# DLRM interaction tower: five Gram chunks and 21 direct products instead of six and 3, with contiguous picks and copies

## The edit

- 20 Gram slots and five chunks instead of 24 and six: six features and the dense row have no slot, and their 21 products are made directly by VectorE for each tile, written to two column blocks, and transposed in two transposes. The 21st lies in the second to last chunk. They depend on fetch groups 0 (now four rows) and 1 (now two).
- The direct products of the next tile stand behind the second bank copy of VectorE instead of ahead of the first.
- Samples are in one order in `feat_T` and in another in `pairs`; the host reorders ids and the dense rows. A pick now writes 16 adjacent samples; before they lay four apart.
- Copies to `feat_T` have the features as their innermost dimension, so that they write those of a group side by side and read PSUM with a stride; the two features of a one-hot phase are copied in one instruction. ScalarE's copies of the dense rows and of the direct products change the order of samples.

```diff
--- before.py
+++ after.py
@@ -14,7 +14,7 @@
 Q = 32
 NSPARSE = 26
 NF = NSPARSE + 1
-NDIRECT = 3
+NDIRECT = 7
 NSLOT = NF - NDIRECT
 GS = 4
 GH = 2
@@ -25,13 +25,14 @@
 
 
 ONEHOT_FEATURES = (9, 10, 14, 16, 17, 18, 20, 22, 25)
-FEATURE_AT = (0, 1, 2, 3, 4, 5, 6, 7, 8, 11, 12, 13, 15, 19, 21, 23, *ONEHOT_FEATURES, 24, 26)
+DIRECT_FEATURES = (15, 19, 21, 23, 24, 26)
+FEATURE_AT = (0, 1, 2, 3, 4, 5, 6, 7, 8, 11, 12, 13, *ONEHOT_FEATURES, *DIRECT_FEATURES)
 ONEHOT_AT = tuple(FEATURE_AT.index(f) for f in ONEHOT_FEATURES)
 PHASES = ((0,), (1, 2), (3, 4), (5, 6), (7, 8))
 HALF = 2
 
 
-FETCH_GROUPS = ((25, 26), (12, 13, 14, 15), (8, 9, 10, 11), (1, 2, 3), (4, 5), (6, 7))
+FETCH_GROUPS = ((21, 22, 23, 24), (25, 26), (8, 9, 10, 11), (1, 2, 3), (4, 5), (6, 7))
 
 GROUPS_IN_PHASE = ((), (), (), (), (5,))
 GROUPS_AFTER_PHASE = ((), (0, 1), (2,), (3, 4), ())
@@ -72,8 +73,8 @@
 
 
 def dlrm_tower(nc, dense, dense_t, ids, ids_onehot, tables, tables_onehot, w1, w2, vec, out):
-    batch, _ = ids.shape
-    nt = batch // P
+    nt = dense.shape[1]
+    batch = nt * P
     h1n = w1.shape[2]
     h2n = w2.shape[1]
     m1 = h1n // P
@@ -91,8 +92,8 @@
     n_ring = n_oc + 4
     assert sorted(FEATURE_AT) == list(range(NF)) and NSLOT % 4 == 0
     assert sorted(ONEHOT_AT + FETCHED) == list(range(1, NF)) and batch == 512
-    assert all(n in FETCH_GROUPS[0] for n in DIRECT[1:])
-    assert n_direct <= 4 * PADS and m2 == 2
+    assert all(n in FETCH_GROUPS[0] + FETCH_GROUPS[1] for n in DIRECT[1:])
+    assert n_direct == 4 * PADS + 1 and m2 == 2
 
     with ExitStack() as ctx:
         def sb(name, shape, dt=F32):
@@ -206,13 +207,14 @@
 
         def copy_group(copy, t, k):
             group = FETCH_GROUPS[k]
-            return copy(feat_T[:, t, :, group[0]:group[-1] + 1].rearrange("d p n -> d n p"),
-                        ps_feat[:, k % 2, 0:len(group), :])
-
-        def copy_onehot(copy, v, e, t0, t1):
-
-            return copy(feat_T[:, t0:t1, :, ONEHOT_AT[PHASES[v][e]]],
-                        ps_onehot[:, v % 2, e, t0 * P:t1 * P].rearrange("d (t p) -> d t p", p=P))
+            return copy(feat_T[:, t, :, group[0]:group[-1] + 1],
+                        ps_feat[:, k % 2, 0:len(group), :].rearrange("d n p -> d p n"))
+
+        def copy_onehot(copy, v, t0, t1):
+
+            n, at = len(PHASES[v]), ONEHOT_AT[PHASES[v][0]]
+            return copy(feat_T[:, t0:t1, :, at:at + n].rearrange("d t p n -> d (t p) n"),
+                        ps_onehot[:, v % 2, 0:n, t0 * P:t1 * P].rearrange("d n b -> d b n"))
 
         def h1_at(t, m):
 
@@ -226,12 +228,20 @@
                 return ps_feat[:, 1, m, :]
             return ps_h2[:, m * P:(m + 1) * P]
 
+        def in_gram_order(columns):
+
+            return columns.rearrange("d (a q g) -> d a g q", q=GB, g=GS)
+
+        def in_pairs_order(columns):
+
+            return columns.rearrange("d (a g q) -> d a g q", q=GB, g=GS)
+
         def pick(copy, u, g, r):
 
             t, a = divmod(u, n_gb)
             src = ps_gram[Q * g:Q * g + NF, buffer_of(u), :, g % GH, r:NSLOT:4].rearrange("j q c -> j c q")
-            p0 = GS * GB * a + g
-            return copy(pairs[Q * r:Q * r + NF, t % 2, :, p0:p0 + GS * (GB - 1) + 1:GS], src)
+            p0 = GB * (GS * a + g)
+            return copy(pairs[Q * r:Q * r + NF, t % 2, :, p0:p0 + GB], src)
 
         block = ctx.enter_context(nc.Block())
 
@@ -251,7 +261,7 @@
                 for c in range(c0, c1):
                     sp.dma_start(w1_sb[:, c, :], w1[:, c, :]).then_inc(w1_in, 16)
 
-            sp.dma_start(idx[:, :], ids.rearrange("(p t) f -> p (t f)", t=nt)).then_inc(idx_in, 16)
+            sp.dma_start(idx[:, :], ids[:, :]).then_inc(idx_in, 16)
             load_ids(0)
             sp.dma_start(stage[:, 0, 0:HALF * P], tables_onehot[0, :, 0:HALF * P]).then_inc(first_half_in, 16)
             sp.dma_start(stage[:, 0, HALF * P:], tables_onehot[0, :, HALF * P:]).then_inc(table_in[0], 16)
@@ -262,7 +272,7 @@
             sp.dma_start(dense_T[:, :, :], dense_t[:, :, :]).then_inc(dense_t_in, 16)
             load_table(3)
             load_ids(3)
-            sp.dma_start(dense_sb[:, :, :], dense.rearrange("(p t) d -> p t d", t=nt)).then_inc(dense_in, 16)
+            sp.dma_start(dense_sb[:, :, :], dense[:, :, :]).then_inc(dense_in, 16)
             load_table(4)
             load_w1(0, 1)
             load_table(5)
@@ -349,7 +359,9 @@
             def transpose_direct(t):
                 pe.wait_ge(direct_ready, n_direct * (t + 1))
                 pe.wait_ge(bank_copied[0], direct_use(t))
-                nc.tensor.transpose(ps_feat[:, 0, 0, :], direct[:, 0, :], ident[:, :]).then_inc(bank_full[0], 1)
+                for e in range(2):
+                    last = nc.tensor.transpose(ps_feat[:, 0, e, :], direct[:, e, :], ident[:, :])
+                last.then_inc(bank_full[0], 1)
 
             def gram(t):
                 if t > 0:
@@ -482,7 +494,8 @@
             def direct_pairs(t, e0, e1):
 
                 if e0 == 0:
-                    dve.wait_ge(rows_in[t][0], 16 * fetched_count(0))
+                    for k in (0, 1):
+                        dve.wait_ge(rows_in[t][k], 16 * fetched_count(k))
                     dve.wait_ge(dense_in, 16)
                 for e in range(e0, e1):
                     i, j = DIRECT_PAIRS[e]
@@ -544,8 +557,6 @@
                         for r in range(4):
                             last = pick(nc.vector.tensor_copy, u, g, r)
                     last.then_inc(pairs_dve, 1)
-                if t + 1 < nt:
-                    direct_pairs(t + 1, 0, n_direct)
                 if 1 <= t < nt - 1:
                     relu_2(t - 1)
                 if t + 1 < nt:
@@ -553,6 +564,7 @@
                     if 1 <= t < nt - 2:
                         copy_y(t - 1)
                     copy_bank0(t + 1, (2,))
+                    direct_pairs(t + 1, 0, n_direct)
                     if t == nt - 2:
                         copy_y(t - 1)
                     copy_bank0(t + 1, (4,))
@@ -588,9 +600,7 @@
 
             def copy_onehot_phase(v):
                 act.wait_ge(onehot_used, n_oc * (v + 1))
-                for e in range(len(PHASES[v])):
-                    last = copy_onehot(nc.scalar.copy, v, e, 0, nt)
-                last.then_inc(onehot_copied, 1)
+                copy_onehot(nc.scalar.copy, v, 0, nt).then_inc(onehot_copied, 1)
 
             def copy_banks(t, groups):
 
@@ -630,21 +640,23 @@
                     copy_banks(0, GROUPS_AFTER_PHASE[v - 1])
                 if v == 2:
                     act.wait_ge(dense_t_in, 16)
-                    nc.scalar.copy(feat_T[:, :, :, 0], dense_T[:, :, :]).then_inc(pad_zero, 1)
+                    nc.scalar.copy(in_gram_order(feat_T[:, :, :, 0].rearrange("d t p -> d (t p)")),
+                                   in_pairs_order(dense_T[:, :, :].rearrange("d t p -> d (t p)"))
+                                   ).then_inc(pad_zero, 1)
 
             v = n_phase - 1
             copy_banks(0, GROUPS_IN_PHASE[v])
             act.wait_ge(onehot_used, n_oc * (v + 1))
             for t0, t1 in ((0, 1), (1, nt)):
-                for e in range(len(PHASES[v])):
-                    last = copy_onehot(nc.scalar.copy, v, e, t0, t1)
-                last.then_inc(onehot_copied, 1)
+                copy_onehot(nc.scalar.copy, v, t0, t1).then_inc(onehot_copied, 1)
             act.wait_ge(vec_in, 16)
             for t in range(nt):
                 for u in range(t * n_gb, (t + 1) * n_gb):
                     if u == t * n_gb:
                         act.wait_ge(bank_full[0], direct_use(t) + 1)
-                        nc.scalar.copy(pairs[:, t % 2, N_CHUNK - 1, :], ps_feat[:, 0, 0, :]
+                        nc.scalar.copy(in_pairs_order(pairs[:, t % 2, N_CHUNK - 1, :]), in_gram_order(ps_feat[:, 0, 0, :]))
+                        nc.scalar.copy(in_pairs_order(pairs[0:Q, t % 2, N_CHUNK - 2, :]),
+                                       in_gram_order(ps_feat[0:Q, 0, 1, :])
                                        ).then_inc(bank_copied[0], 1)
                         act.wait_ge(bank_copied[0], direct_use(t) + 1)
                     act.wait_ge(gram_done, u + 1)
@@ -662,7 +674,7 @@
 
 
 FETCHED_TABLES = [FEATURE_AT[n] - 1 for n in FETCHED]
-INPUTS = ["r_dense_features", "ids"] + [f"tbl_{f}" for f in FETCHED_TABLES] + ["W_top2"]
+INPUTS = [f"tbl_{f}" for f in FETCHED_TABLES] + ["W_top2"]
 
 
 def kernel(**inputs):
@@ -681,8 +693,10 @@
     for name in INPUTS:
         give(name, inputs[name])
 
-    ids = np.asarray(inputs["ids"])
-    ids = ids.reshape(P, -1, NSPARSE)[:, :, [f - 1 for f in ONEHOT_FEATURES]]
+    samples = np.arange(P).reshape(-1, GS, GB).transpose(0, 2, 1).reshape(-1)
+    ids = np.asarray(inputs["ids"]).reshape(P, -1, NSPARSE)[samples]
+    give("ids", ids.reshape(P, -1))
+    ids = ids[:, :, [f - 1 for f in ONEHOT_FEATURES]]
     ids = np.ascontiguousarray(ids.transpose(2, 1, 0)).reshape(1, -1)
```

(6 more changed lines are left out.)

## The program it belongs to

```python
def interaction(dense_features, sparse_features):          # (512, 128), (512, 26, 128)
    combined = jnp.concatenate([dense_features[:, None, :], sparse_features], axis=1)
    interactions = jnp.einsum('bnd,bmd->bnm', combined, combined)
    interactions_flat = interactions[:, _TRIU_I, _TRIU_J]   # 27 * 26 / 2 = 351
    return jnp.concatenate([dense_features, interactions_flat], axis=1)

e = jnp.stack([tbl_0[ids[:, 0]], ..., tbl_25[ids[:, 25]]], axis=1)
z = interaction(r_dense_features, e)
h = jnp.concatenate([z, r_dense_features], axis=1)          # 607 wide
h = jnp.maximum(h @ W_top1 + b_top1, 0.0)                   # 607 x 512
h = jnp.maximum(h @ W_top2 + b_top2, 0.0)                   # 512 x 256
y = h @ W_top3                                              # 256 x 1
```

## Where the time went without the edit

| what | before |
|---|---|
| median of 3 runs | 117.75 us (116.56 to 118.72) |
| profiled execution, its own time | 116.63 us |
| its span, first to last instruction | 114.5 us |
| granted TensorE clock, mean | 0.970 |
| TensorE busy | 100.6 us (88%) |
| VectorE / ScalarE / GpSimd busy | 69.1 / 68.8 / 68.5 us |
| gram of the four tiles starts at | 43.8, 60.7, 76.0, 94.8 us |

### Profiler output for the unedited kernel

One profiled execution on the slowest core, in us unless ns is written; L12 is line 12 of the kernel. 1 busy time (PEld: TensorE's weight loads), 2 busy tenths in 40 slices (PEclk: granted clock), 3 DMA queues, 4 the chain that ended last, 5 costly groups with the idle time before them and its releaser, 6 DMA issues.

```text
span 114.5 us, 2589 instructions
## 1 busy us (share of the span) xinstructions
PE 100.6 (88%) x1038; PEld 89.7 (78%) x1038; DVE 69.1 (60%) x158; ACT 68.8 (60%) x131; POOL 68.5 (60%) x76
## 2 busy tenths in 40 slices
PE   5599999999999997918999989999889888829992
PEld 4357788888888776918999979999789779829981
DVE  5999999997997400795321996407973222970031
ACT  4175999999999906890345973367913612960200
POOL 3787877877777777677777767777776600000000
PEclk9999999999999999995999999999999999995999
DMA  2999998999798112212112211222211100000000
GB/s 57 269 267 397 379 305 277 312 298 359 251 293 276 47 54 64 50 46 64 53 46 62 63 47 46 69 52 52 62 53 46 46 23 6 0 0 6 0 0 1
DMA packets 6748, 13.72 MB, mean 120 GB/s; under 512 B 1937, under 2 KB 2705, under 8 KB 6737
## 3 DMA queue, kind: packets, MB, share of 16 engines
q1 hardware_dynamic: 4560, 9.11, 24.3%
q0 software_dynamic: 2176, 4.46, 13.9%
HBM read 13.56 MB, written 0.00 MB: 118 GB/s over the span
## 4 chain that ended last, share of the span: by engine, by line
PE 70%; ACT 17%; DVE 5%; DMA 3%; issue 2%; SPq 1%; ACTq 0%; DVEq 0%
PE ps_gram L334 30%; PE ps_h L404 20%; ACT pairs L234 14%; PE ps_gram L374 7%; PE ps_feat L346 6%; DVE pairs L234 4%; DMA stage<-in_tables_onehot 3%; PE ps_h L431 3%; PE ps_feat L404 2%; ACT stage L608 1%; PE ps_h L440 1%; PE ps_feat L431 1%; ACT tbl_hi L614 1%; ACT feat_T L214 1%; ACT feat_T L209 1%
## 5 line engine op out<-in xcount | busy, mean ns | idle before, releaser
L303 POOL DMA_INDIRECT rows<-in_tbl,idx x68 | 67.7, 995 | 21.6 <-issue 20.4
L234 DVE COPY pairs<-ps_gram 27x96 f32<-27x96 f32 x64 | 20.7, 323 | 19.6 <-PE ps_gram L374 10.8
L404 PE MATMUL ps_h<-pairs,w_sb 128*128 128x128 f32 x168 | 24.1, 302 | 6.7 <-ACT pairs L234 4.0
L404 PEld LDWEIGHTS ps_h<-pairs,w_sb 128*128 128x128 f32 x168 | 22.6, 215 | 7.4 <-DVE pairs L234 7.4
L234 ACT COPY pairs<-ps_gram 27x96 f32<-27x96 f32 x64 | 20.8, 325 | 4.3 <-PE ps_gram L374 3.5
L209 ACT COPY feat_T<-ps_feat 128x256 f32<-128x256 f32 (+2 forms) x15 | 12.4, 855 | 17.6 <-PE ps_feat L346 17.5
L478 DVE TENSOR_SCALAR onehot<-ids_all,row_of 128x1024 fp32r<-128x1024 int16 (+1 forms) x35 | 22.0, 695 | 0.0
L334 PE MATMUL ps_gram<-onehot,tbl_hi 128*128 128x512 f32 x72 | 19.7, 425 | 1.4 <-ACT tbl_hi L612 1.2
L334 PEld LDWEIGHTS ps_gram<-onehot,tbl_hi 128*128 128x128 f32 x72 | 14.0, 203 | 5.6 <-issue 1.8
L334 PE MATMUL ps_gram<-onehot,tbl_lo 128*128 128x512 f32 x72 | 17.9, 400 | 0.0
L374 PEld LDWEIGHTS ps_gram<-feat_T 128*59 128x59 f32 x512 | 14.5, 134 | 2.6 <-issue 2.5
(11 more groups left out here) (40 smaller groups left out, 56.4 us busy)
## 6 DMA issues: line engine op xcount, KB each, us to landing
stage<-in_tables_onehot SPq DMA_DIRECT2D x8, 512.0 KB, 6.4
w_sb<-in_w_sb SPq DMA_DIRECT2D x8, 256.0 KB, 5.0
rows<-in_tbl,idx POOLq DMA_INDIRECT x68, 2.6
ids_all<-in_ids_onehot SPq DMA_DIRECT2D x4, 256.0 KB, 6.7
w_sb<-in_W_top SPq DMA_DIRECT2D x1, 512.0 KB, 6.1
stage<-in_tables_onehot SPq DMA_DIRECT2D x1, 384.0 KB, 3.7
dense_T<-in_dense_t SPq DMA_DIRECT2D x1, 256.0 KB, 8.0
dense_sb<-in_r_dense_features SPq DMA_DIRECT2D x1, 256.0 KB, 7.1
```

The source lines that it names most:

```text
L234: return copy(pairs[Q * r:Q * r + NF, t % 2, :, p0:p0 + GS * (GB - 1) + 1:GS], src)
L303: pool.indirect_dma_start(rows[:, t % 2, rows_slot(n), :], None, tables[f][:, :], bass.IndirectOffsetOnAxis(ap=idx[:, c:c + 1], axis=0),). ...
L404: last = nc.tensor.matmul(h1_at(t, m), w1_pair[:, c, m * P:(m + 1) * P], pairs[:, t % 2, c, :], start=False, stop=(c == N_CHUNK - 1), skip ...
```

## A guess before measuring

Waits through TensorE and the ScalarE and VectorE picks bound the tile-joining stages, with gathers capping early gains at 1.4 us; then picks 1.5, instructions 0.9 and clock 1.7 take 114.5 to about 109.5, time 112.5 us, range 110.0 to 115.8.

## Measured

Faster: a run takes 4.4% less time than it did.

The changed kernel took 111.85 us (median of 4 runs, 111.15 to 112.45) and the kernel before 117.26 us (4 runs, 116.56 to 118.72): a ratio of 0.956, 95% interval 0.945 to 0.967. In the later jobs the kernel before ran at two levels of mean TensorE clock, and the ratios with an interval given there compare with its fastest runs alone, so that they show smaller gains than the medians of all runs beside them.

A forecast was written before the change was run, and what follows sets the result against it.

The forecast's parts named there:

- mechanism for the last tile: Behind the last gram: faster picks give 1.5 us, eight fewer layer 1 instructions 0.9, the recovered TensorE clock 1.7.
- the cap: GpSimd's untouched gathers, last start 89.94 us, keep the last gram from starting before about 93.4; first three tiles bring 1.4 us.
- what was added from the span to the time: Whole kernel: a span of about 109.5 us was taken to mean a time of about 112.5 us.
- Price of a pick: Picks per tile: 80 elements in runs of 16 take about 241 ns, 1.3 us less per tile on the path.
- The strongest way to the other side: Picks and bank copies: strided PSUM reads cost like strided writes, products delay grams, clock still falls; ends at 118.5 us.
- The clock: Last layer 1: pick wait under 1 us returns most of 1.7 us; about 1.3 at the first tile.
- The products: VectorE, between second and third bank copy: 18 more per tile, 3.9 us, hold the next gram, offsetting tiles 1 and 2.
- The sum: Whole kernel: 1.4 us at most before the last gram, then 1.5, 0.9 and 1.7; 114.5 becomes about 109.5 us.

## Review

### Why the prediction was right

The prediction was 112.5 us within 110.0 to 115.8, and 111.85 us was measured, against 117.26 before. Its mechanism for the last tile held. Two other steps did not: the most that the first three tiles can bring (the cap) came out at nothing, and what was added from the span to the time was too much. The two misses go opposite ways, and that the number is so close is luck in part.

**Main cause.** The layout of samples, and in it the picks. They copied 16 samples to places 16 bytes apart, and now write them side by side. For the same 96 elements VectorE takes 250 ns instead of 323, and with the 80 elements of the changed kernel 232 ns (ScalarE 218 instead of 324). In the last tile, where nothing hides them, layer 1 starts 1.6 us sooner after the gram, and TensorE waits 0.87 us instead of 2.46, so that its clock stays at 2.4 GHz: 20 instructions in 2.50 us, where 24 had taken 4.54, most of them at 1.2 GHz. With the whole layout alone (samples reordered and features copied side by side, old slots, old products) the kernel took 112.33 us against 117.01 (ratio to the fastest runs of the kernel before 0.974, 0.969 to 0.979); with the new slots, chunks and products alone 117.49 at best, and up to 122.94 us. With the order of samples alone it took 114.08 against 117.39, with a ratio of 0.979 whose interval, 0.949 to 1.010, includes 1: that the layout is the cause is shown, and how it divides between picks and bank copies less firmly.

**Price of a pick: right.** A pick of 80 adjacent elements was priced at 241 ns; it took 232 on VectorE and 218 on ScalarE. The 1.04 ns per adjacent element in that price was too high for ScalarE: with the new layout its bank copies of 256 and 512 elements take 380 and 586 ns, 0.80 per element. The strongest way to the other side, that reading PSUM with a stride costs what writing with one does, didn't come: a bank copy that now reads with 512-byte steps and writes runs of four fell from 1052 to 701 ns, and a copy of 128 elements that now reads with 16-byte steps took 274 ns after 291. The Trainium skill, page "SBUF — State Buffer", section "Specifications (TRN2)", says that SBUF wants at least two hits in a 16-byte line and that each cross to a new line costs. The writes agree: some 1.8 ns per element at one element per line, 0.8 (ScalarE) to 1.1 (VectorE) in runs. It gives PSUM lines of 8 bytes there; a penalty for ScalarE's and VectorE's strided reads doesn't show in these copies.

**The clock: right.** The step was that a wait under 1 us keeps the clock and returns 1.7 us. It did: the 4.1 us won behind the last gram are 1.6 us of wait and 2.5 us of shorter layer 1, of which eight fewer instructions make 0.9 and the clock the other 1.6. The kernel before had a mean clock below 1 in every one of its 14 runs of one job (0.985, or 0.966 to 0.971 as in the profile with its two falls; spans 112.9 to 114.8 or 114.8 to 116.2), and the changed kernel kept 1.0 in seven of eight. Ten matmuls of no use in the last wait of the kernel before took 1.9 us off its median (115.13 against 117.01), which is about a third of the whole gain; against its fastest runs alone the ratio is 0.993, with an interval up to 1.000. Whether the clock falls after a given wait is not certain: after the same 2.7 us in the first tile it fell in one profile and not in another. And the changed kernel still has a long wait, for gathered rows at 86 to 89 us: it was 2.00 us in one profile, without a fall, and 2.09 us in another, with one. Seven of eight is thus partly luck. The Trainium skill, "TensorE: Matmul & The Clock Gate", Part 1, calls the number of slow matmuls at the start of a kernel run-variable. Here the falls behind a wait vary in the same way.

**The products: right.** 18 more per tile were priced at 3.9 us and forecast to hold the next gram and to take back nearly all that picks and layer 1 give. The second gram waited 1.58 us for VectorE. From the first gram to the second it took 14.98 us, against 16.84 in the profile of the kernel before, whose clock had fallen in that tile, and 15.38 in the profile with the matmuls of no use in the last tile, whose clock had not: without the clock 0.4 us are won. With the layout alone it took 14.22. With strided picks and bank copies the same products made TensorE wait 2.06 us and run the gram at half the clock (5.23 us instead of 3.67).

**The cap: the step that failed.** The step was that the last gather starts at 89.94 us and allows a last gram at 93.4, up to 1.4 us sooner. The distance between the two held (3.4 us where 3.5 were forecast), and the kernel before with ten matmuls of no use in its last wait, in a profile whose clock never fell, had its last gram at 93.70, 3.7 us behind its last gather. But here the gather started at 91.58 and the gram at 94.99, 0.2 us later than before. Two things were wrong. The start of the last gather was taken as fixed, and it moves from run to run: in two profiles of the changed kernel it was 91.58 and 90.27, in seven profiles of all kernels with 68 gathers it lay between 89.94 and 91.58. Here 0.7 us of the delay was there at the fifth gather, after one that took 2.32 us instead of 1.48, and 1.4 us by the 21st. And the gathers were said to be untouched, but beside the 21 products they take 0.97 to 1.04 us instead of 0.94: from the 21st to the last the chain took 59.2 to 59.5 us in three profiles with 21 products and 59.0 to 59.2 in four with 3. What causes the early delay stays open. The cap doesn't act only at the end either: TensorE waited five times for rows between 69 and 92 us, 5.6 us in all, so the 1.9 us won by the second gram were gone at the last. With four gathers left out, in a run whose gathers were 1.3 us ahead anyway, the last gram came at 93.51 instead of 94.99; there the 21 products held the third gram, and later the copy of the outputs and with it layer 2.

**The sum.** Behind the last gram 1.5 + 0.9 + 1.7 = 4.1 us were forecast, and the spans show 19.7 us before and 15.6 after, 4.1. (The span of 109.5 comes out when the clock is counted at two thirds, 1.1 us.) Ahead of it up to 1.4 us were forecast and -0.2 came, so the profiled span was 110.6 us, 1.1 above the forecast. From span to time the forecast added 3.0 us, the distance of a median from the span of one profile. In the runs of the changed kernel the time is 1.8 to 1.9 us longer than the span, and before it was 2.1 to 2.2. This, and the three faster runs beside the profiled one, bring the median 0.65 us below the forecast. Four of the eight runs of this kernel had spans of 109.2 to 109.5 us, but none of these was profiled, and that their gathers ended sooner is likely and not shown.

**What the slots are worth.** With the layout in place 0.5 to 0.6 us (112.33 with six chunks and 3 products, 111.85 and 111.76 with five and 21), but on different chips and with single runs that overlap (112.15 to 113.36 against 111.03 to 113.58). By the traces it is 1.2 us behind the last gram, half of which the later gathers of that profile hide.

### What to carry to other kernels

Price a strided copy by two sizes of it and one contiguous copy of the same kernel (here 324 ns for 96 and 601 ns for 256 strided elements, 291 ns for 128 adjacent ones): fixed part and slope fell out of three groups of the profile, and gave the new pick within about 10%. Put the run of adjacent elements on the side that is written, and let the PSUM side be strided, if need be by reordering the samples on the host.
A wait of TensorE like those here (2.0 to 2.7 us) cost its length and, behind seven of the ten of them in the profiles, a stretch at half clock, 1.3 to 2.8 us where it fell into one group of instructions; a saving that makes it short is worth both. Before adding up what earlier stages give, look for an engine that is never on the path but paces it, here GpSimd with a gather each 1.25 us: it takes what is won ahead of its last piece. And take its end from more than one profile, as here it moved by as much as the whole term.

### What the runs showed of the hardware

- A write step of 16 bytes cost as much per element as one of 128 bytes: ScalarE's picks of 80 and 96 elements at 16 bytes took 296 and 324 ns, 1.75 ns per element, its bank copies of 256 and 512 at 128 bytes 601 and 1,053 ns, 1.77. Runs of two already help: the one-hot copy of two features took 1,398 ns for 1,024 elements, where two copies of 512 had taken 1,143 each.
- Bank copies of 256 and 512 elements written in runs of two and four took 380 and 586 ns on ScalarE (0.80 ns per element) and 424 and 692 on VectorE (1.05).
- Reads of PSUM with steps of 16, 256 and 512 bytes had no price that shows: a copy of 128 elements that now reads with 16-byte steps took 274 ns after 291, the bank copy that reads with 512-byte steps 701 after 1,052, and ScalarE's picks, which read with steps of 256 bytes, grew by 0.81 ns per element from 80 to 96 elements (218 and 231 ns). Steps of 2,048 bytes (the one-hot copies) weren't separated from the change of the writes.
- The granted clock went to 0.50 for 3 to 7 us behind seven of ten waits of 2.0 to 2.7 us in the profiles, and not behind the three of 2.00, 2.21 and 2.72. Behind the waits of 1.0 to 1.8 us in them it never fell. With shorter waits in a row (0.39, 0.49 and 0.87 us between 84.9 and 89.1 us) it fell once.
- The chain of 68 gathers isn't of fixed length: its last start varied by 1.6 us, and most of that arose in the first 31 us, while tables were loaded. Beside back-to-back products on VectorE a gather took 0.97 to 1.04 us instead of 0.94.
